# Chosen tokens: the first maxima moved behind the fourth projection, the first squares on two engines

**Profiler page.** The page is one execution under the profiler, slowest core; times in us unless marked ns, Lnnn a source line. Parts: engine busy times, 40 slices in busy tenths (PEclk is TensorE's granted clock), DMA queues, the critical chain, the costliest instruction groups (busy, mean ns, idle before and its releaser), DMA issues. The chain is left out here.

```text
span 1817.5 us, 25655 instructions
## 1 busy us (share of the span) xinstructions
PE 1568.5 (86%) x9526; PEld 955.6 (53%) x9559; DVE 1273.3 (70%) x2058; ACT 887.4 (49%) x1434; POOL 578.0 (32%) x557
## 2 busy tenths in 40 slices
PE   4788889888768979978999999999997878888886
PEld 3444444443346638755666665666664534444443
DVE  3367778778643555655677776777756699999995
ACT  3355555454444526525343333433432477777763
POOL 3124342232420002113112121111200397777770
PEclk9899999999887889989999999999998899999999
DMA  4112112212442343541011202102011321211111
GB/s 158 47 47 93 57 60 70 93 70 70 167 180 82 115 176 104 197 145 47 1 59 35 71 25 59 59 24 82 1 58 36 131 109 52 74 67 64 53 47 47
DMA packets 73235, 142.34 MB, mean 78 GB/s; under 512 B 8369, under 2 KB 17733, under 8 KB 72858
## 3 DMA queue, kind: packets, MB, share of 16 engines
q1 hardware_dynamic: 72154, 137.55, 21.8%
q0 software_dynamic: 960, 3.15, 0.6%
HBM read 97.67 MB, written 43.01 MB: 77 GB/s over the span
## 5 line engine op out<-in xcount | busy, mean ns | idle before, releaser
L2800 POOL TENSOR_TENSOR E_y<-E_y,E_centre 128x1024 f32<-128x1024 f32 x64 | 151.2, 2363 | 10.1 <-ACT E_y L2829 7.8
L1395 ACT ACTIVATE D_oT<-D_OB 128x512 fp32r<-128x512 f32 x64 | 38.3, 599 | 223.0 <-DVE D_OB L1712 223.0
L2715 PE MATMUL E_OP<-E_w2q,E_yb 128*128 128x512 bf16 x509 | 125.6, 403 | 25.0 <-issue 18.9
L2792 POOL TENSOR_SCALAR E_centre<-E_hs,E_cw,E_cb 128x512 f32<-128x512 f32 x64 | 108.6, 1697 | 57.7 <-DVE E_hs L2882 57.4
L2705 PE MATMUL E_HP<-E_xT,E_w1q 128*128 128x512 bf16 x482 | 121.2, 391 | 2.3 <-ACT E_xT L2806 0.4
L1684 DVE TENSOR_TENSOR D_q_low<-D_PJ,D_q_high 128x512 fp32r<-128x512 f32 x60 | 41.5, 691 | 94.9 <-ACT D_q_high L1371 94.9
L2891 DVE SCALAR_TENSOR_TENSOR E_y<-E_hs,E_cw,E_y 128x512 f32<-128x512 f32 x128 | 107.1, 875 | 0.0
L1464 PE MATMUL D_PJ<-D_xT_high,D_wq_high 128*128 128x512 f32 x240 | 100.6, 419 | 0.1
L2715 PEld LDWEIGHTS E_OP<-E_w2q,E_yb 128*128 128x128 bf16 x512 | 51.6, 103 | 92.6 <-issue 44.0
L573 PE MATMUL A_TX<-A_wo,A_oT 128*128 128x512 f32 x176 | 90.6, 640 | 7.1 <-PEq L1048 7.1
L1464 PE MATMUL D_PJ<-D_xT_high,D_wq_low 128*128 128x512 f32 x240 | 94.3, 393 | 0.0
(11 more groups left out here) (403 smaller groups left out, 4153.3 us busy)
## 6 DMA issues: line engine op xcount, KB each, us to landing
A_x<-in_x SPq DMA_DIRECT2D x8, 1024.0 KB, 5.4
A_res<-in_x SPq DMA_DIRECT2D x8, 1024.0 KB, 5.5
xn_d<-A_xn SPq DMA_DIRECT2D x8, 1024.0 KB, 4.7
x_d<-A_res SPq DMA_DIRECT2D x8, 1024.0 KB, 6.2
W_raw<-in_w1T SPq DMA_DIRECT2D x16, 512.0 KB, 3.7
W_raw<-in_w2T SPq DMA_DIRECT2D x16, 512.0 KB, 3.7
D_res<-x_d SPq DMA_DIRECT2D x8, 1024.0 KB, 6.0
x_d<-D_res SPq DMA_DIRECT2D x8, 1024.0 KB, 4.5
```

The costliest lines, as they stand in the source:

```text
L2715: mm = pe.matmul(OP[:, :], yb[:, k, c * P:(c + 1) * P], w2q[:, k, :], start=k == 0, stop=k == MC - 1)
L2792: pool.tensor_scalar(U[i % 2][:, 0, :], hs[i % NBUF][:, 0, 1:TILE + 1], cw[:, 2 * p, 1:2], cb[:, 2 * p:2 * p + 1], ALU.mult, ALU.add).then ...
L2800: pool.tensor_tensor(y, y, U[i % 2][:, :, :], ALU.add).then_inc(t0, 1)
```

**Old kernel.**

| | before |
|---|---|
| median of 3 runs (lowest to highest) | 1818.0 us (1815.43 to 1829.16) |
| the profiled execution's own time / its span | 1819.27 us / 1817.5 us |
| mean granted TensorE clock of the span | 0.938 |
| TensorE matmuls busy | 1568.5 us (86%) |
| VectorE busy | 1273.3 us (70%) |
| ScalarE busy | 887.4 us (49%) |
| GpSimd busy | 578.0 us (32%) |
| this stage, from its first square to the next stage's first matmul | 539.0 to 656.4 us |

**Computes.**

```python
scores = x @ w_router
_, idx = jax.lax.top_k(scores, CAP)                    # CAP = 256
x_sel = jnp.take_along_axis(x, idx[:, :, None], axis=1)
h = rmsnorm(x_sel, g1)                                 # x * rsqrt(mean(x*x) + eps) * g1
qkv = (h @ W_qkv.T).reshape(Bq, CAP, 3, H, HD)         # H = 16 heads of HD = 32
q, k, v = jnp.moveaxis(qkv, 2, 0)
att = jnp.einsum('bqhd,bkhd->bhqk', q, k) / math.sqrt(HD)
att = jnp.where(mask, -jnp.inf, att)                   # causal
att = jax.nn.softmax(att, axis=-1)
o = jnp.einsum('bhqk,bkhd->bqhd', att, v).reshape(Bq, CAP, Dq)
```

**Modification.** TensorE computes the scores for the first unit's maxima after the fourth projection (the first of v) and not after the seventh, turns the maxima after the sixth and makes the seventh projection behind that. VectorE reduces these maxima, and ScalarE copies them out, at the corresponding places. So that banks 5, 6 and 7 are free then, the projections four to seven use banks 3, 0, 1 and 4. The attention's first scores wait for six projections to be copied out. At the stage's start ScalarE squares two of the four row tiles and VectorE the other two with a multiply that sums (`tensor_tensor_reduce`); VectorE normalises only when all four sums are scaled, and the three low parts of weights that it makes there come between its normalisations.

```diff
--- before.py
+++ after.py
@@ -2054,6 +2054,7 @@
 
         stat, ve, sc, out, turned, h_hi, h_lo = (sem("1" + n) for n in (
             "stat", "var", "rstd", "normed", "turned", "hT_high", "hT_low"))
+        stat_dve = sem("1stat_dve")
         made, ev, low, w_hi, w_lo = (sem("qkv_" + n) for n in ("made", "kept", "low", "w_high", "w_low"))
         names = ("m_scores", "m_three", "m_max", "m_hi", "m_lo", "m_turned", "mT_ready", "s_made", "probs", "pv", "rz", "oT",
                  "m2_zeroed", "mask_ok")
@@ -2079,7 +2080,7 @@
         q, k_, v = 0, QT, 2 * QT
         outs = [q, k_, q + 1, v, v + 1, v + 2, v + 3, k_ + 1, q + 2, k_ + 2, q + 3, k_ + 3]
         HEAD = 7
-        bank_of = [4, 5, 6, 7, 0, 1, 2, 6, 7, 6, 7, 6]
+        bank_of = [4, 5, 6, 3, 0, 1, 4, 6, 7, 6, 7, 6]
         V_AT = outs.index(v)
         whole, tile_cols = slice(0, KD), lambda m: slice(m * P, (m + 1) * P)
         parts = [(whole, tile_cols(m)) for m in outs[:V_AT]] + [(slice(k, k + 1), slice(2 * D, 3 * D)) for k in range(KD)]
@@ -2192,14 +2193,17 @@
                 pe.wait_ge(w_in, 16 * 4)
                 for n in range(NS):
                     turn_rows(pe, n, out, turned)
-                for i in range(HEAD):
+                for i in range(V_AT + 1):
                     project(i)
-                pe.wait_ge(ev, V_AT + 1)
+                pe.wait_ge(ev, V_AT)
                 pe.wait_ge(low, V_AT)
                 pe.wait_ge(mask_ok, 1)
                 scores_for_max(0)
+                for i in range(V_AT + 1, HEAD - 1):
+                    project(i)
                 turn_maxima(0)
-                pe.wait_ge(ev, HEAD)
+                project(HEAD - 1)
+                pe.wait_ge(ev, HEAD - 1)
                 for n in range(UN):
                     scores(n)
                     if n + 1 < UN:
@@ -2230,20 +2234,21 @@
                     act.activation(mT[:, :], mps, ACT.Copy).then_inc(m_te, 1)
 
                 act.wait_ge(w_in, 16 * 4)
-                for n in range(NS):
+                for n in range(HALVES):
                     act.activation(hn[:, n, :], xs[:, n, :], ACT.Square, accum_out=ss[:, n:n + 1]).then_inc(stat, 1)
-                    if n < AHEAD:
-                        high_w(n)
+                for i in range(AHEAD):
+                    high_w(i)
                 act.wait_ge(turned, NS)
                 for k in range(KD):
                     act.activation(hh[:, k, :], PS[:, k, :], ACT.Copy).then_inc(h_hi, 1)
                 for i in range(HEAD):
+                    if i == HEAD - 1:
+                        keep_mT(0)
                     for part in new_parts[i]:
                         high_w(part)
                     keep(i)
                     if i < EARLY:
                         measure_piece(act, wb, i)
-                keep_mT(0)
                 for n in range(UN):
                     for g in range(HG):
                         act.wait_ge(s_mm, HG * n + g + 1)
@@ -2299,23 +2304,31 @@
 
                 dve.wait_ge(w_in, 16 * 4)
                 dve.memset(m2[:, :, :], 0.0).then_inc(m2z, 1)
+                for n in range(HALVES, NS):
+                    dve.tensor_tensor_reduce(hn[:, n, :], xs[:, n, :], xs[:, n, :], 1.0, 0.0, ALU.mult, ALU.add,
+                                             ss[:, n:n + 1]).then_inc(stat_dve, 1)
                 for n in range(NS):
-                    mean_square(dve, n, stat, ve)
+                    if n < HALVES:
+                        mean_square(dve, n, stat, ve)
+                    else:
+                        dve.wait_ge(stat_dve, n - HALVES + 1)
+                        dve.tensor_scalar(ss[:, n:n + 1], ss[:, n:n + 1], 1.0 / D, RMS_EPS, ALU.mult, ALU.add)\
+                           .then_inc(ve, 1)
+                for n in range(NS):
+                    normalise(dve, n, 0, sc, out)
                     if n < AHEAD:
                         low_w(n)
-                    if n:
-                        normalise(dve, n - 1, 0, sc, out)
-                normalise(dve, NS - 1, 0, sc, out)
                 dve.tensor_copy(mask[:, :, :], maskf[:, :, :]).then_inc(mask_ok, 1)
                 for k in range(KD):
                     dve.wait_ge(h_hi, k + 1)
                     dve.tensor_tensor(hl[:, k, :], PS[:, k, :], hh[:, k, :].bitcast(F32), ALU.subtract).then_inc(h_lo, 1)
+                dve.wait_ge(m2z, 1)
                 for i in range(HEAD):
+                    if i == V_AT:
+                        maxima(0)
                     for part in new_parts[i]:
                         low_w(part)
                     low_qk(i)
-                dve.wait_ge(m2z, 1)
-                maxima(0)
                 for n in range(UN):
                     if n + 1 < UN:
                         maxima(n + 1)
```

**Predicted.** TensorE was taken to bound the stage from the first projection on. Hidden waits of 3.1 us plus 2.3 us of clock gave 5.4 us, with 5 us taken as likeliest: 1813 us, range 1807 to 1820 us.

**Outcome.** Change in run time: -0.31%.

| | before | after |
|---|---|---|
| median of 20 runs (lowest to highest) | 1820.05 us (1813.81 to 1829.16) | 1814.51 us (1807.91 to 1822.9) |
| ratio, 95% interval | | 0.9969 [0.9954, 0.9983] |
| span of the profiled execution, mean granted clock | 1817.5 us, 0.938 | 1812.1 us, 0.943 |
| the stage, first square to the next stage's first matmul | 117.4 us | 111.0 us |

The kernel became faster by 0.31%, some 5.6 us (3.1 to 8.4 us by the interval). The timeline of the changed kernel shows what became of the two waits; the number in front is the start, the second the duration, and a bracket, where there is one, the idle time ahead of it.

A forecast was written before the change was run, and what follows sets the result against it.

The forecast's parts named there:

- The hidden waits: Before the first unit's first scores: TensorE's idle 2.56 us for VectorE's reduction and 0.56 us for ScalarE's copy go, 3.1 us.
- The clock: First scores and second unit's scores for maxima: 6.4 us at half clock; if the clock stays up, 2.3 us less.
- The next pause: Second unit's maxima, near 582 to 584.7 us: untouched, clock expected to fall there, nothing counted for the projection behind.
- The squares: Stage's start: halved squares gain little, VectorE gets two more passes of about 0.7 us; 0, give or take 0.5 us.
- the delay of 2 us or more that was feared: First projection: busier VectorE delays it 2 us or more, clock falls later over projections; time near 1820 us, no own chance.
- the start: Stage's start, up to the last normalisation, again near 545.2 us on VectorE: counted as 0, give or take 0.5 us.

**Why the time fell by about what was predicted.**

The main cause of the measured 5.6 us is that TensorE's pause ahead of the first unit's scores is gone, and with it the fall of TensorE's clock that followed. The two are of about the same size: 3.0 us of waiting, and 2.8 us of half clock up to the second unit's scores, by one profile of each kernel.

**The hidden waits.** The prediction took 3.1 us for them: 2.56 us in which TensorE waited for VectorE to reduce the first maxima, and 0.56 us for ScalarE's copy. From the first projection to the first scores the kernel took 26.9 us before and 23.9 us after, 3.0 us less. VectorE's reduction is as long as it was; it now runs under two projections. When the turn alone was put right behind the scores for the maxima, so that the projections no longer covered the reduction, a wait of 2.49 us was back and the first scores came 3.4 to 4.1 us later, in two executions. The 3.0 us also hold a difference that has nothing to do with the waits: the first projection starts at half clock (0.43 us from the start of one matmul to the next, and 0.23 us later), for 4.0 us in the profile before and 4.7 us in the one after. With the new order alone, the squares left as they were, it was 3.1 us, and the first scores came 23.2 us after the first projection, 3.7 us less than before. With half of these differences taken out, as half clock costs about half of its time, both give 3.3 to 3.4 us by estimate for the waits, somewhat more than the 3.1 us of the sum; the turn, which took 0.40 us at half clock before and takes 0.29 us now, is part of that.

**The clock.** The prediction saw the granted clock at 1.00 ahead of the pause and 0.50 behind it, and took 2.3 us for the first scores and the second unit's scores for maxima, which would run at full clock without the pause. From the start of their first matmul to that of the last they took 6.4 us before and 3.9 us after, 2.5 us less. That the pause is what lowered the clock, and not the narrow matmuls, was shown by filling it in the old kernel with matmuls whose results nobody reads: the wait remained, the clock stayed at 1.00, the same work took 3.9 us, and the stage fell from 117.4 to 114.2 us, 2.8 us of it up to the second unit's scores. The Trainium skill ("TensorE: Matmul & The Clock Gate", section "Loop structure matters more than you think") says that the loop nest determines whether matmuls stay warm, that is, at the full clock. The trace agrees: the order of the same matmuls decides between the two levels of the granted clock for the first scores, 0.50 (1.2 GHz) before and 1.00 (2.4 GHz) with projections in the pause.

**What was left out of the sum.** The next pause, for the second unit's maxima, was expected to take the clock down again, and the projection behind it to gain nothing. The clock did fall there (0.58 in the pause, 0.54 behind it), but that projection took 5.1 us (577.0 to 582.1 us) where it had taken 5.4 us (585.0 to 590.4 us), because the clock was back for its last matmuls. This 0.3 us was missed. With the new order alone it took 4.5 us, in two executions (576.0 to 580.5 us in the first), as the clock fell only when it had begun, so the term is worth 0.3 to 0.9 us and not nothing.

**The squares.** The prediction gave them 0 us, give or take 0.5 us, since VectorE gets the passes that ScalarE loses. The first projection starts 9.4 us after the first square, 0.3 us sooner than before, so the delay of 2 us or more that was feared for a busier VectorE did not come. With the squares alone changed the stage took 117.5 us, as long as before, and the whole kernel 1.0018 [1.0002, 1.0033] of the time; with the order alone it took 0.9962 [0.9945, 0.998]. So the squares add nothing to the gain that the timing shows. The 0.3 us themselves are steady (9.4 us in all four profiles with the squares shared, 9.7 us in all four without), but the half clock behind them lasted 3.5 to 4.7 us in the former and 3.1 to 4.0 us in the latter, which can take them back. That the squares are the cause of that isn't shown, nor whether they cost something elsewhere.

**The sum.** Predicted were 3.1 + 2.3 = 5.4 us. The profiles give 3.0 + 2.8 us up to the second unit's scores, 0.3 us at the start and 0.3 us in the rest of the loop, 6.4 us for the stage, and the timing 5.6 us with an interval of 3.1 to 8.4 us. The steps that were mis-sized are the clock (2.3 us, where 2.5 us and the 0.3 us of the projection behind the second pause were measured) and the start (0 for 0.3 us). The last part of the loop is no measure for either: from the second unit's scores to the next stage, two executions of the same instructions, on two chips, took 68.9 and 64.7 us. That the timing's 5.6 us lie within 0.2 us of the forecast is in part luck, with an interval that wide. The time forecast, 1813 us, was 1.5 us below the measured 1814.51 us because it started from 1818.0 us, the median of three runs of the kernel before; that of twenty is 1820.05 us.

**What to carry to other kernels.**

Price a pause of TensorE twice: the time of the wait, and the half-clock work behind it, which can be as much again (here 3.0 and 2.8 us). Independent matmuls that must run anyway, put behind the request for a reduction and ahead of its use, take away both. To tell the two prices apart, fill the pause with matmuls that nobody reads: what the kernel gains then is the clock's share alone.

**What the runs showed of the hardware.**

The granted clock also fell while TensorE was busy without a break by its records. In the kernel before, a wait of 1.02 us ends at 597.03 us with the turn of the third unit's maxima, and no idle time of 0.1 us or more follows until the clock falls near 604 us, inside the third unit (PE, PEld, DVE, ACT, POOL, granted clock, DMA share, GB/s):

```profile
599.50:603.00 3.50, 3.50 (x55) 2.37 (x53) 0.87 (x2) 2.76 (x6) 0.00 (x0) 1.00 0.08 5
603.50:607.50 4.00, 4.00 (x40) 2.50 (x40) 3.16 (x8) 1.73 (x5) 0.00 (x0) 0.57 0.61 177
```

A group of the weighing matmuls (128 by 32, eight of 256 columns) took 1.10 us there; where the clock stayed up it took 0.66 us. A unit with such a dip took 10.1 to 10.2 us and showed no idle time in it, one without took 9.7 us and waited 1.02 us for VectorE, so that much of the dip's loss only takes the place of that wait.

Where these dips come differs from one execution to another. The kernel with the new order alone once had units of 9.7 us without a dip and then some 14 us at half clock over the last units, and in its second execution, on another chip, neither that stretch nor its cost: its stage took 113.0 us and then 108.9 us. A single profile of this stage is therefore good to some 2 us either way, unless one compares parts that are bounded by a known pause.

The half clock at the first projection's start differs too. With the turn put right behind the scores for the maxima, 11 matmuls ran at half clock there in one execution and 8 in the other, on another chip. The Trainium skill ("TensorE: Matmul & The Clock Gate", section "What's actually happening") says that one and the same kernel showed 6, 11 or 14 matmuls at the low clock from run to run. The trace agrees, with 11 and 8 for the same instructions.
